# A Mamba-2 and feed-forward layer: the scan in source pieces of 64 tokens, with two sequences on the two partition halves

### Which function is being tuned?

```python
zxbcdt = hidden_states @ in_proj_w.T                 # gate, x, B, C, dt
xBC = silu(conv4(xBC) + conv_b)                      # causal convolution, 4 taps
dt = softplus(dt + dt_bias);  Adt = -exp(A_log) * dt
# chunked in the reference; without chunks it is, for source j <= target i:
# y[i] = sum_j (C[i] . B[j]) * exp(cum[i] - cum[j]) * dt[j] * x[j] + D * x[i],  cum = cumsum(Adt)
y = y * silu(gate)
y = (yg * rsqrt(mean(yg * yg) + EPS)) * norm_w       # by group of 1024 channels
x = layernorm(hidden + y @ out_proj_w.T)
g = x @ (gate_wq * gate_scale).T;  u = x @ (up_wq * up_scale).T
x = layernorm(x + (g * u) @ (down_wq * down_scale).T)
```

### What was edited?

Sources are taken in 4 pieces of 64 tokens, with 256, 192, 128 and 64 target columns. Sequence 2q lies on the lower 64 partitions and sequence 2q+1 on the upper ones. Pieces 0 and 3 are packed in one tile of 320 columns, pieces 1 and 2 in the other, so there are still eight scores per block. A product in `scan` has 64 rows of source and 64 columns of weights, and four of them (two heads, two sequences) follow each other; `scan` has 32 products per block instead of 16. The activations lie in the order of the pieces, so `x_silu`, `y_skip` and the transposes of a block wait for both halves of the tokens instead of one. The cumulative sums are loaded by 32 transfers per block instead of 16, of the same bytes. In the first stage B and C get their silu in one ACT instruction instead of a tanh on ACT and a product on DVE, the table is made in four products of 64 weight columns for each tile, the input x arrives and is split in halves, and the work on dt is put in other places of the order. In the last stage the down weights are multiplied by `dsc` before they are split, instead of the result of every tile.

```diff
-SC = L + P
+Q = P // 2
+NCH = L // Q
+PAIR = 2
+SC = 5 * Q
+def piece(c):
+    v = 0 if c in (0, 3) else 1
+    n = L - c * Q
+    o = 0 if c < 2 else SC - n
+    return v, slice(o, o + n)
...
             def load_cum(k, q):
-                for p in range(0, P, STAIR):
-                    for to, of in ((p, p), (L + p, P + p)):
-                        n = L - of
-                        sp.dma_start(to_rows[p:p + STAIR, :, to:to + n],
-                                     rows[:, of:L].unsqueeze(0).broadcast_to([STAIR, 4, n])).then_inc(cum_in[q], 16)
+                for b in range(PAIR):
+                    for c in range(NCH):
+                        v, cols = piece(c)
+                        for o in range(0, Q, STAIR):
+                            n = L - c * Q - o
+                            sp.dma_start(cum_i[b * Q + o:b * Q + o + STAIR, q, :, v, cols.stop - n:cols.stop],
+                                         rows[:, b, L - n:L].unsqueeze(0).broadcast_to([STAIR, 2, n])).then_inc(cum_in[q], 16)
...
-            for c in range(KC):
-                act.wait_ge(x_in[c], 16)
-                act.copy(r(x_hi[:, c, :]), x_raw[:, c, :]).then_inc(x_hi_done, 1)
+            for q in range(2):
+                o = slice(q * HALF, (q + 1) * HALF)
+                for c in range(KC):
+                    act.wait_ge(x_in[c][q], 16)
+                    act.copy(r(x_hi[:, c, o]), x_raw[:, c, o]).then_inc(x_hi_done, 1)
...
-                    tanh(s * 4 + (i - 2), i % 2, bc_act(par)[:, i // 2, (i % 2) * HALF:(i % 2 + 1) * HALF])
+                    act.wait_ge(ip_free, s * 4 + (i - 1))
+                    dst = bc_act(par)[:, i // 2, (i % 2) * HALF:(i % 2 + 1) * HALF]
+                    act.activation(dst.rearrange("p (b t) -> p b t", b=PAIR), xq(i % 2), ACT.Silu, scale=2.0).then_inc(bc_done, 1)
...
-                    act.activation(df[:, u % 2, 0:L], cum_i[:, b // 2, h, b % 2, 0:L], ACT.Exp,
-                                   bias=neg_cum_j[:, 2 * b, head])
-                    act.activation(df[:, u % 2, L:SC], cum_i[:, b // 2, h, b % 2, L:SC], ACT.Exp,
-                                   bias=neg_cum_j[:, 2 * b + 1, head]).then_inc(exp_done, 1)
+                    for c in ((0, 3), (1, 2))[half]:
+                        _, cols = piece(c)
+                        last = act.activation(df[:, u % 2, cols], cum_i[:, q, h, half, cols], ACT.Exp,
+                                              bias=neg_cum_j[:, 4 * q + c, head])
+                    last.then_inc(exp_done, 1)
...
-            def x_silu(k, q, par):
-                silu(k * 2 + (32 + q), q, x_act[:, par, q * HALF:(q + 1) * HALF])
+            def x_silu(k, p, par):
+                x = one_of_pairs(x_act[:, par, :], p)
+                dve.wait_ge(tanh_done, k * 2 + 2)
...
-            def y_skip(k, q, par):
-                x = x_act[:, par, q * HALF:(q + 1) * HALF]
-                dve.wait_ge(diag_done, k * 4 + (2 * q + 6))
+            def y_skip(k, p, par):
+                x = one_of_pairs(x_act[:, par, :], p)
+                dve.wait_ge(diag_done, k * 4 + 8)
...
                     x_tap(k + 1, 1, 2, nxt)
+                    x_tap(k + 1, 1, 3, nxt)
                     x_silu(k + 1, 0, nxt)
-                    x_tap(k + 1, 1, 3, nxt)
...
-                y_skip(k, 0, par)
                 if ahead:
                     x_silu(k + 1, 1, nxt)
+                y_skip(k, 0, par)
                 y_skip(k, 1, par)
...
+            def down_scaled(n, par):
+                dve.wait_ge(fd_raw_in[par], (n - par) * 8 + 16)
+                dve.tensor_tensor(wo_raw[:, par, 0:HID], wo_raw[:, par, 0:HID].bitcast(I32), dsc,
+                                  ALU.mult).then_inc(fd_scaled, 1)
...
-                dve.tensor_tensor(xc[:, 0, :], ip[:, t % 2, :], dsc, ALU.mult).then_inc(fo_free, 1)
-                dve.wait_ge(fo_free, t + 3)
-                dve.tensor_tensor(acc[:, t, :], acc[:, t, :], xc[:, 0, :], ALU.add).then_inc(fo_step, 1)
+                dve.tensor_tensor(acc[:, t, :], acc[:, t, :], ip[:, t % 2, :], ALU.add).then_inc(fo_free, 1)
...
             def turn(k, q, par):
-                pe.wait_ge(silu_done, k * 2 + (35 + q))
+                pe.wait_ge(silu_done, k * 2 + 4)
...
             def scan(k, b, par):
-                for j in range(2):
+                for c in ((0, 3), (1, 2))[b % 2]:
+                    _, cols = piece(c)
                     for h in range(2):
-                        cols = slice(0, L) if j == 0 else slice(L, SC)
-                        last = pe.matmul(yp[h * HD:(h + 1) * HD, q, o + j * P:o + L],
-                                         xs[:, par, 2 * b + j, h * HD:(h + 1) * HD],
-                                         m_sb[:, 2 * b + h, cols], start=(j == 0), stop=(j == 1),
-                                         skip_group_check=True)
+                        for p in range(PAIR):
+                            rows = slice(p * Q, (p + 1) * Q)
+                            last = pe.matmul(yp[h * HD:(h + 1) * HD, p, q * L + c * Q:(q + 1) * L],
+                                             xs[rows, par, 4 * q + c, h * HD:(h + 1) * HD],
+                                             m_sb[rows, 2 * b + h, cols], start=(c == 0), stop=(c == 2),
+                                             skip_group_check=True)
```

More of the change, by code:

```diff
@@ L76, in build @@
         h_sb = work[:, 0:FB * TOK].rearrange("p (k t) -> p k t", k=FB)
-        g_stage = work[:, 0:2 * BATCH * SC].rearrange("p (r b c) -> p r b c", r=2, b=BATCH)
+        g_stage = work[:, 0:2 * BATCH * SC].rearrange("p (r v c) -> p r v c", r=2, v=2 * PAIR)
         dt_relu, dt_e, dt_l, dt_t = (work[:, (3 + i) * TOK:(4 + i) * TOK] for i in range(4))
@@ L113, in build @@
         SS = 448
-        x_in, c_in, acc_in, g_in = [sem(f"x_in{c}") for c in range(KC)], sem("c_in"), sem("acc_in"), sem("g_in")
+        x_in, c_in, acc_in, g_in = [[sem(f"x_in{c}_{q}") for q in range(2)] for c in range(KC)], sem("c_in"), sem("acc_in"), sem("g_in")
+        dtp_in = sem("dtp_in")
         raw_in = [sem("raw_in_even"), sem("raw_in_odd")]
@@ L168, in bc_act, with by_piece, in_pieces, one_of_pairs @@
             return x_act if par else g_act
+        def by_piece(x):
+            return x.rearrange("p (b c t) -> p c b t", b=PAIR, c=NCH)
+        def in_pieces(x):
+            return x.rearrange("p (c b t) -> p c b t", b=PAIR, c=NCH)
+        def one_of_pairs(x, p):
+            return x.rearrange("p (s b t) -> p b s t", b=PAIR, t=Q)[:, p]
+        def xq(q):
+            return xc[:, :, q * L:(q + 1) * L]
         def chunk_tile(c):
@@ L329, in mask_g @@
             def mask_g(g, par):
[L330 to L333, removed]
+                for v in range(2 * PAIR):
+                    pool.wait_ge(g_evac, g * 4 + (v + 3))
+                    o = g_stage[:, par, v, :].rearrange("p (a c) -> p a c", a=5)
+                    m = mask[:, v % 2, :].rearrange("p (a c) -> p a c", a=5)
                     pool.tensor_tensor(o, o, m, ALU.mult).then_inc(g_masked, 1)
@@ L346, in _ @@
             split_lo(3, 1, 1024, 10)
+            pool.wait_ge(c_in, 16 * 3)
             mask_g(0, 0)
             split_lo(4, 0, 1024, 10)
+            mask_g(1, 1)
+            split_lo(5, 1, 1024, 10)
+            mask_g(2, 0)
+            split_lo(6, 0, 1024, 10)
             pool.wait_ge(dt_dve, 7)
             pool.tensor_tensor(dt_l[:, :], dt_l[:, :], dt_t[:, :], ALU.mult).then_inc(dt_pool, 1)
+            mask_g(3, 1)
+            split_lo(7, 1, 1024, 10)
             pool.wait_ge(dt_pool, 1)
-            pool.tensor_tensor(dt_l[:, :], dt_l[:, :], dt_e[:, :], ALU.mult).then_inc(dt_pool, 1)
+            pool.tensor_tensor(dt_t[:, :], dt_l[:, :], dt_e[:, :], ALU.mult).then_inc(dt_pool, 1)
+            mask_g(4, 0)
+            split_lo(8, 0, 1024, 10)
             pool.wait_ge(dt_pool, 2)
[L355 to L361, removed]
+            for q in range(2):
+                o = slice(q * HALF, (q + 1) * HALF)
+                pool.tensor_tensor(in_pieces(dt_l[:, o]), by_piece(dt_t[:, o]), by_piece(dt_relu[:, o]),
+                                   ALU.add).then_inc(dt_ready, 1)
+            for q in range(2):
+                o = slice(q * HALF, (q + 1) * HALF)
+                pool.wait_ge(dt_ready, q + 1)
+                pool.tensor_scalar(by_piece(dt_t[:, o]), in_pieces(dt_l[:, o]), rate[:, 0:1], -1.0, ALU.mult,
+                                   ALU.mult).then_inc(dt_pool, 1)
             mask_g(5, 1)
@@ L436, in _ @@
             act.activation(dt_e[:, :], dt_e[:, :], ACT.Exp, scale=-1.0).then_inc(dt_act, 1)
+            act.wait_ge(dt_act, 4)
+            act.activation(dt_l[:, :], dt_e[:, :], ACT.Ln, bias=ones[:, 0:1]).then_inc(dt_act, 1)
             def tap0(seq, c, bank, buf, col, par):
                 act.wait_ge(ip_done, seq + 1)
-                act.wait_ge(silu_done, c + 1)
-                act.activation(xc[:, buf, :], bank, ACT.Identity, bias=prm[:, par, col + 4:col + 5],
```

(126 more changed lines are left out.)

123 lines of the change are left out of this document (60 added, 63 removed).

### What does the profiler show before the change?

How to read it: one execution, slowest core, us unless ns; L and a number is a source line. 1 busy time by engine, 2 the same in 40 slices (tenths; PEclk the granted TensorE clock), 3 DMA queues, 4 the chain that set the end, 5 groups by cost and what they waited for, 6 DMA issues and landing times.

```text
span 1700.8 us, 33316 instructions
## 1 busy us (share of the span) xinstructions
PE 1659.1 (98%) x8672; PEld 1309.0 (77%) x8672; DVE 1328.8 (78%) x2040; ACT 1010.9 (59%) x1985; POOL 536.7 (32%) x460
## 2 busy tenths in 40 slices
PE   7798999999999999999999999999999999899998
PEld 6687777777777777777777787778777777688876
DVE  6987898788878887888788879887898788863245
ACT  5455777477647764776477547755775577432221
POOL 2554443144314421442244224422442244210000
PEclk9999999999999999999999999999999999999999
DMA  4125554055405541554155314531553154012100
GB/s 161 57 98 165 134 131 118 17 130 136 114 16 132 130 111 26 127 132 104 32 133 127 98 38 131 134 86 46 130 130 84 49 134 123 26 44 74 31 25 37
DMA packets 175551, 159.58 MB, mean 94 GB/s; under 512 B 68896, under 2 KB 151072, under 8 KB 175392
## 3 DMA queue, kind: packets, MB, share of 16 engines
q1 hardware_dynamic: 175520, 159.22, 35.3%
HBM read 150.23 MB, written 8.91 MB: 94 GB/s over the span
## 4 chain that ended last, share of the span: by engine, by line
PE 81%; DVE 7%; issue 5%; ACT 4%; POOL 1%; DMA 1%; DVEq 0%; ACTq 0%; SPq 0%; POOLq 0%
PE ip L1015 46%; PE ip L1162 17%; PE yp L1112 9%; PE ip L1219 3%; PE tr L1090 3%; DVE xc L701 2%; PE yp L1015 1%; DVE m_sb L797 1%; ACT sq L563 1%; DVE work L707 1%; DVE yt_lo L810 1%; ACT df L514 1%; PE yp L1155 1%; ACT yt_hi L522 1%; ACT xc L441 1%
## 5 line engine op out<-in xcount | busy, mean ns | idle before, releaser
L1015 PE MATMUL ip<-x_hi,w_hi 128*128 128x512 f32 x1264 | 519.2, 411 | 4.6 <-DVE xc L701 2.9
L1015 PE MATMUL ip<-x_hi,w_lo 128*128 128x512 f32 x1264 | 500.6, 396 | 0.0
L1015 PE MATMUL ip<-x_lo,w_hi 128*128 128x512 f32 x1264 | 500.2, 396 | 0.0
L701 DVE SCALAR_TENSOR_TENSOR xc<-ip,prm,xc 128x510 f32<-128x510 f32 (+2 forms) x432 | 317.5, 744 | 27.7 <-ACT xc L441 10.7
L512 ACT ACTIVATE df<-cum_i,neg_cum_j 128x256 f32<-128x256 f32 x512 | 240.8, 470 | 125.9 <-DVE m_sb L797 113.7
L797 DVE SCALAR_TENSOR_TENSOR m_sb<-df,g_sb 128x384 f32<-128x384 f32 x512 | 270.7, 550 | 31.8 <-ACT df L514 24.7
L1015 PEld LDWEIGHTS ip<-x_hi,w_hi 128*128 128x128 f32 x1264 | 238.2, 188 | 65.3 <-issue 12.6
L1015 PEld LDWEIGHTS ip<-x_hi,w_lo 128*128 128x128 f32 x1264 | 238.5, 189 | 57.9
L1015 PEld LDWEIGHTS ip<-x_lo,w_hi 128*128 128x128 f32 x1264 | 238.9, 189 | 49.1
L381 POOL TENSOR_TENSOR work<-work 128x512 f32 (+1 forms) x128 | 188.0, 1488 | 203.7 <-DVE work L804 203.7
L317 POOL TENSOR_TENSOR w_lo<-w_raw,w_hi 128x1024 fp32r<-128x1024 f32 x71 | 157.9, 2225 | 244.6 <-ACT w_hi L423 243.6
(11 more groups left out here) (113 smaller groups left out, 2086.8 us busy)
## 6 DMA issues: line engine op xcount, KB each, us to landing
w_raw<-in_pack SPq DMA_DIRECT2D x64, 514.5 KB, 3.5
wo_raw<-out_pack SPq DMA_DIRECT2D x64, 257.0 KB, 2.7
cum_i<-cum_scratch SPq DMA_DIRECT2D x128, 128.0 KB, 2.3
cum_i<-cum_scratch SPq DMA_DIRECT2D x128, 112.0 KB, 2.3
cum_i<-cum_scratch SPq DMA_DIRECT2D x128, 96.0 KB, 2.2
cum_i<-cum_scratch SPq DMA_DIRECT2D x128, 80.0 KB, 2.1
cum_i<-cum_scratch SPq DMA_DIRECT2D x128, 64.0 KB, 2.3
g_scratch<-work SPq DMA_DIRECT2D x8, 768.0 KB, 3.6
```

The lines of the kernel that those rows point to most:

```text
L701: dve.scalar_tensor_tensor(o[:, :, s:], i[:, :, :L - s], prm[:, par, col + 3 - s:col + 4 - s], o[:, :, s:], ALU.mult, ALU.add).then_inc(co ...
L1015: last = pe.matmul(bank, r(w[:, par, at:at + P]), r(x[:, c, q * HALF:(q + 1) * HALF]), start=(n == 0), stop=(n == 3 * KC - 1))
```

### What were the times without the change?

| | |
|---|---|
| time, median of 3 runs | 1702.34 us (1702.33 to 1705.19) |
| profiled execution, its own time | 1702.58 us |
| span of its trace | 1700.8 us |
| PE busy | 1659.1 us, 98% |
| DVE busy | 1328.8 us, 78% |
| ACT busy | 1010.9 us, 59% |
| POOL busy | 536.7 us, 32% |
| `scan`, L1112 on PE | 181.0 us in 2048 records |
| `score`, L797 on DVE | 270.7 us in 512, 550 ns each |
| DMA | 159.58 MB, 175551 packets, 35.3% of 16 engines |

### Faster or slower?

The kernel now needs 8.2% more time.

The changed kernel takes 1843.31 us (median of 4 runs, 1843.15 to 1843.46) where the kernel before took 1703.49 us in the same comparison: a ratio of 1.082, with 1.0801 to 1.0839 as 95% interval. It is 140 us slower. The profiled execution has a span of 1841.5 us.

The account below looks back on a forecast made before the run. TensorE was taken to bound the main loop. From 1702 us, 19 for the scan, 8 and 3 for the first stage and 1 for the end came off, giving 1671 us, range 1650 to 1704.

Parts of the forecast that it names:

- The step that failed: Main loop, SyncE queue: twice the transfers for the cumulative sums land in time, issued some 8 us ahead; no cost counted.
- VectorE's bubble: Main loop: waiting for both tanh and silus costs about 0.7 us, roughly cancelled by 0.5 us from shorter scores.
- The scan: Main loop on TensorE: scan falls from 2.75 to about 2.45 us, 0.3 us less per block, 19 us over 64 blocks.
- The named way to the other side: Scan: 64x64 products fail to overlap or weight loads and issue bind; scan 3.2 us, whole 1725 us; slower 0.16.
- The first stage and the end: First stage: about 8 us from TensorE's waits, 3 us from smaller tables; end: one VectorE step less, about 1 us.

### Why was the prediction wrong?

The forecast was 1671 us, faster; measured were 1843 us, 140 us slower. The main cause is the queue of SyncE, which issues the transfers of the cumulative sums. The change doubles them from 16 to 32 per block at the same bytes. The queue issues one about every 0.50 us (32 in 15.89 us); with the two weight loads and the steps of the loop between them it needs 17.7 to 18.0 us for a block, where TensorE needed 15.03. Splitting the transfers of the old kernel in the same way, and nothing else, took it from 1704.0 to 1834.7 us.

**The step that failed.** The prediction said that twice the transfers "land in time, being issued some 8 us ahead", and so put their cost at nothing. That is a statement about one transfer's delay, where the rate of the queue counted: the time from one issue to the next, times their number, against the length of a block. Being early helps for the first block behind a burst, which did take 14.8 us; after it a queue that needs 17.8 us per block falls behind and sets the pace. The rate could be read from the old trace, where the 16 issues of a block span 8.91 us with one pause of about 1 us between two eights, each of 3.8 us. The busy share of the DMA engines says nothing on this: it was 0.47 in a block of the changed kernel while the queue waited for nothing. The Trainium skill, "DMA: Bandwidth & Descriptors", section "Issuing engines are not separate DMA queues", says of the sequencer's time to start a transfer that it "is usually small relative to the DMA itself". For one transfer the trace agrees (0.50 us against 2.0 us to landing); for 32 in a row it is what bounds the kernel. The Trainium skill, "DMA: Bandwidth & Descriptors", section "Rules for kernel authors", advises one transfer over all partitions in place of two to the partition halves. The change went the other way: two sequences that had shared a transfer to the same partitions now lie on the two halves and have one each. No run here has a transfer of these sums over all partitions; the nearest, 64 rows in place of twice 32, took 0.78 us of the queue in place of 1.00.

**VectorE's bubble.** The prediction put the later silu and `y_skip` (the step that adds the scan's result to D times the activations) at 0.7 us per block and let the shorter scores and spare time absorb it. The size was right (VectorE idles 0.7 us ahead of the silus once the transfers are halved, 1.0 us in the changed kernel), the conclusion was not. The spare time of an engine is no reserve for a chain that runs through two engines: taps, tanh, silus, `y_skip`, scores, gate, exp and the next taps form a ring of VectorE and ScalarE, and its length, not VectorE's 13 us of work, sets the pace once the queue does not. With 16 transfers (of 11% more bytes, and with a quarter of A in the decays, which changes values only) the changed kernel still took 1725.6 us at 15.30 us per block, and with 16 of half those bytes 1720.6. The new order and its waits put alone into the old kernel took it to 1759.1 us. Moving one `y_skip` into the bubble, on top of the halved bytes, took 1720.6 down to 1684.3 us.

**The scan.** The prediction had 2.75 us going to 2.45; it went to 2.34, close to the 2.29 that the columns alone give. So the saving was 0.41 us per block and not 0.3, but 0.15 us of it went back at the first transposes, and a block that neither queue nor ring holds is 0.24 us shorter than before (14.79 against 15.03). The named way to the other side, products of 64x64 that do not overlap or are held by weight loads and issue, with 1725 us, did not happen: the loss came from elsewhere and was six times that case's 23 us.

**The first stage and the end.** 11 us were expected from the first stage and 13.8 us came (the first score starts at 147.7 instead of 161.5 us); 1 us was expected at the end and 0.6 came. These gains are real, and are contained in the 1843 us. Which of the several edits of the first stage brought them was not tried one by one.

Taken together, the main loop became 155.1 us longer and the rest 14.4 us shorter, which is the 140.7 us between the two spans. The queue accounts for most: with half the transfers 118 us come back. The ring costs less on its own than the queue and is hidden under it in the changed kernel, where the slower of the two sets the pace (17.8 us of queue against 15.3 us of ring); so the two losses do not add up (131 us and 55 us in the old kernel by themselves).

What stays open is what the changed kernel would do with all of its source rows, the moved `y_skip` and transfers that fit the block. The 16 transfers of 64 rows take 12.4 us per block. With the weight loads and the steps between, the queue waited only 2.1 us in two blocks of 15.3 us, so by an estimate it has work for 14.2 us, little less than the 14.8 us of TensorE; this was not tried, nor was issuing a part of the transfers from another engine.

### What carries over to other kernels?

Treat a DMA queue as an engine: count its issues per turn of the loop, multiply with the distance between issues that the queue's timeline shows, and compare with the loop's period; bytes and the busy share of the DMA engines did not show this limit. When a change reorders steps on an engine with spare time, follow the ring through the other engines and back to the same step, since a bubble of 0.7 us in a ring of 15 us is paid in full once the ring is the longest. A step that waits for nothing new belongs in such a bubble: one moved instruction was worth 36 us here, once the queue no longer held the kernel.

### What did the runs show of the hardware?

The distance between two issues on the queue did not depend on the bytes, nor on how many runs of consecutive numbers each partition gets, and did depend on the partitions: transfers to 32 of them came every 0.50 us, with two runs for each (8 to 64 KB) as with four (16 to 128 KB, in the kernel before), those to 64 partitions with two runs each (32 to 128 KB) every 0.78 us (16 in 12.41 us). Four runs on 32 partitions and two on 64 are the same number of runs, so it is not that number. Nor is the number of partitions alone a rule: the weight loads, with one run for each of 128, have records of 0.35 us, close to the 0.32 us of the transfers to 32 partitions. Why those to 64 take longer is open. Halving the number of transfers by doubling their partitions took the queue's work from 15.9 to 12.4 us per block, not to 8.

Four products of 64x64 on different quarters of the array do run side by side in float32: a scan of 64 records and 1280 columns (counting each four as one) took 2.34 us, 1.83 ns per column, where pairs took 2.75 us for 1536, 1.79 ns per column. With pieces down to 64 columns the weight loads and the issue of twice as many products cost next to nothing.
